# A causal mask moved from matmuls of its own into the contraction, and subtractions of the middle batches moved from VectorE to GpSimd

### Which function is being tuned?

```
x = x + deltanet(layernorm(x))          # a gated scan over tokens, 8 heads of 16, with its own layer norm at the end
x = x + layernorm(x) @ sign(W_ffn).T
x = x + attention(layernorm(x))         # 16 heads of 8 features, rotary q and k, causal
x = x + layernorm(x) @ sign(W_ffn).T

# attention, for each batch and head:
scores = q @ k.T / sqrt(8)
scores = where(key index > query index, lowest float32, scores)
ctx    = softmax(scores) @ v
```

### What was edited?

1. The mask becomes part of the contraction. 48 rows (`MARKS`) are put under the 75 of `qs` and `ks`. Token t of a tile of 128 belongs to row t // 3; the query side holds minus a power of two there, the key side a power of two for every key behind it, with three pairs of powers (`MARK`) for t % 3, so that a key after the query gets -2^24 or less and any other next to nothing. The matmul of the diagonal tile contracts over 123 rows (`K_DIAG`); the other columns of the same group have a matmul of their own, over 72 rows in the maxima and over 75 in attention. The matmuls with the identity go.
2. The rows are made once: 7 short DVE operations, 2 transposes on PE, one ACT copy, and 6 transfers of 48 rows by 8 heads by 512 (bf16), two for each of the 3 places. They stand in batch 0's `maxima` step, on SP behind the load of the third batch's x. PE waits for `marks_in` in the first three stages; the first exp waits for all six, because the rows are made in `pT`.
3. The diagonal matmul of the maxima reads rows 72 to 74 too, which hold the maxima of an older stage. A ninth transfer for each stage writes zeros there (3 rows, in pieces of 128 elements); `N_STACK` grows by 16.
4. In batches 1 to 6 the four subtractions L1469 and L1480 go from DVE to GpSimd, 24 operations of 128x512 in all. On GpSimd they stand among the scan's `spread` and `xe` products and the attention's power.
5. All five orders are written anew. PE has the same steps and one more (1301 letters), DVE 1105 for 1128, POOL 176 for 152.

```
-                            pe.matmul(o, qs[0:K_MAX, f % RING, h, qt * P:(qt + 1) * P], ks[0:K_MAX, f % RING, h, 0:width],
-                                      start=True, stop=False, skip_group_check=True)
-                            mm = pe.matmul(o[:, qt * P:(qt + 1) * P], ident_bf, future_qk,
-                                           start=False, stop=True, skip_group_check=True)
+                            own_tile = slice(qt * P, (qt + 1) * P)
+                            if qt > 0:
+                                pe.matmul(o[:, 0:qt * P], qs[0:K_MAX, f % RING, h, own_tile],
+                                          ks[0:K_MAX, f % RING, h, 0:qt * P], start=True, stop=True, skip_group_check=True)
+                            mm = pe.matmul(o[:, own_tile], qs[0:K_DIAG, f % RING, h, own_tile],
+                                           ks[0:K_DIAG, f % RING, h, own_tile], start=True, stop=True, skip_group_check=True)
...
-                        pe.matmul(o, ks[0:K_ALL, place, h, kt * P:(kt + 1) * P], qs[0:K_ALL, place, h, kt * P:T],
-                                  start=True, stop=False, skip_group_check=True)
-                        mm = pe.matmul(o[:, 0:P], ident_bf, future_kq, start=False, stop=True, skip_group_check=True)
+                        own_tile = slice(kt * P, (kt + 1) * P)
+                        mm = pe.matmul(o[:, 0:P], ks[0:K_DIAG, place, h, own_tile], qs[0:K_DIAG, place, h, own_tile],
+                                       start=True, stop=True, skip_group_check=True)
+                        if kt + 1 < C:
+                            mm = pe.matmul(o[:, P:width], ks[0:K_ALL, place, h, own_tile], qs[0:K_ALL, place, h, (kt + 1) * P:T],
+                                           start=True, stop=True, skip_group_check=True)
...
+                    sp.dma_start(qs[K_MAX:K_ALL, f % RING, :, :].rearrange("p h (c t) -> p (h c) t", t=P), zeros
+                                 ).then_inc(stacked[f % RING], 16)
...
             def maxima(b):
+                if b == 0:
+                    yield
+                    sp.wait_ge(marks_ready, 1)
+                    for place in range(RING):
+                        for side, dst in enumerate((qs, ks)):
+                            sp.dma_start(dst[K_ALL:K_DIAG, place, :, :],
+                                         marks[:, side, :].unsqueeze(1).broadcast_to([MARKS, HH, T])
+                                         ).then_inc(marks_in[place], 16)
...
+                for side in range(2 if residues_aside(b) else 0):
+                    yield
+                    pool.wait_ge(part0, b * 2 + side + 1)
+                    pool.tensor_tensor(rope1[:, side, :], qkf[:, side, :], parts[:, 0, side, :], ALU.subtract).then_inc(res1, 1)
+                for side in range(2 if residues_aside(b) else 0):
+                    yield
+                    pool.wait_ge(part1, b * 2 + side + 1)
+                    pool.tensor_tensor(parts[:, 2, side, :], rope1[:, side, :], parts[:, 1, side, :],
+                                       ALU.subtract).then_inc(part2, 1)
...
+                        if n == 0 and b == 0:
+                            for place in range(RING):
+                                act.wait_ge(marks_in[place], 32)
...
-                for side in range(2):
+                for side in range(0 if residues_aside(b) else 2):
                     yield
                     dve.wait_ge(part0, b * 2 + side + 1)
                     dve.tensor_tensor(rope1[:, side, :], qkf[:, side, :], parts[:, 0, side, :], ALU.subtract).then_inc(res1, 1)
...
+        def residues_aside(b):
+            return 0 < b < B - 1
```

More of the change, by code:

```diff
@@ L258, in hybrid_block @@
         x_in = sem("x_in")
-        ones_in = sem("ones_in")
+        ones_in = [sem("ones_in%d" % place) for place in range(RING)]
         cleared = sem("cleared")
@@ L341, in hybrid_block @@
         stacked = [sem("stacked%d" % place) for place in range(RING)]
+        marks_ps = sem("marks_ps")
+        marks_step = sem("marks_step")
+        marks_ready = sem("marks_ready")
+        marks_in = [sem("marks_in%d" % place) for place in range(RING)]
         max_step = sem("max_step")
@@ L373, in hybrid_block @@
         ident = cst[:, C_ID:C_ID + P]
+        after = cst[:, C_AFTER:C_AFTER + P]
         tri = cst[:, C_TRI:C_TRI + P]
@@ L377, in hybrid_block @@
         ident_bf = cbf[:, 0:P]
-        future_qk = cbf[:, P:2 * P]
         future_kq = cbf[:, 2 * P:3 * P]
@@ L434, in _ @@
             for place in range(RING):
[L435 removed]
+                sp.dma_start(ks[K_MAX:K_ALL, place, :, :], ones[:, 0:HH, :]).then_inc(ones_in[place], 16)
             def norm(b):
@@ L743, in maxima @@
             def maxima(b):
+                if b == 0:
+                    yield
+                    act.wait_ge(marks_ps, 1)
+                    act.activation(marks.rearrange("p s (c t) -> p s c t", c=C),
+                                   ps[0:MARKS, BK_MAX, :].bitcast(BF16)[:, 0:2 * P].rearrange("p (s t) -> p s t", s=2)
+                                   .unsqueeze(2).broadcast_to([MARKS, 2, C, P]), ACT.Copy).then_inc(marks_ready, 1)
                 for f in (2 * b, 2 * b + 1):
@@ L997, in maxima @@
                 banks = max_banks(b)
+                if b == 0:
+                    yield
+                    pe.wait_ge(masks_in, 16)
+                    pe.wait_ge(marks_step, 7)
+                    for side in range(2):
+                        mm = pe.transpose(ps[0:MARKS, BK_MAX, :].bitcast(BF16)[:, side * P:(side + 1) * P],
+                                          marks_tok[:, side, :], ident_bf)
+                    mm.then_inc(marks_ps, 1)
                 for f in (2 * b, 2 * b + 1):
@@ L1484, in maxima @@
             def maxima(b):
+                if b == 0:
+                    yield
+                    dve.wait_ge(consts_in, 16)
+                    unused = slice(len(range(0, P, 3)), MARKS)
+                    dve.tensor_scalar(marks_tok[:, :, unused], ident[:, 0:2 * (MARKS - unused.start)]
+                                      .rearrange("p (s r) -> p s r", s=2), 0.0, None, ALU.mult).then_inc(marks_step, 1)
+                    for k in range(3):
+                        n = len(range(k, P, 3))
+                        for side, (table, mark) in enumerate(((ident, -MARK[2 - k]), (after, MARK[k]))):
+                            to, columns = marks_tok[:, side, 0:n], table[:, k:P:3]
+                            if k == 0:
+                                ins = dve.tensor_scalar(to, columns, mark, None, ALU.mult)
+                            else:
+                                dve.wait_ge(marks_step, 2 * k + 1)
+                                ins = dve.scalar_tensor_tensor(to, columns, mark, to, ALU.mult, ALU.add)
+                            ins.then_inc(marks_step, 1)
                 s = Steps(max_step, b * MAX_STEPS)
```

85 lines of the change are left out of this document (45 added, 40 removed).

### What did one profiled run look like?

The page is one execution under the profiler, slowest core; times in us unless marked ns, Lnnn a source line. Parts: engine busy times, 40 slices in busy tenths (PEclk is TensorE's granted clock), DMA queues, the critical chain, the costliest instruction groups (busy, mean ns, idle before and its releaser), DMA issues.

```text
span 750.9 us, 17433 instructions
## 1 busy us (share of the span) xinstructions
PE 653.8 (87%) x6640; PEld 375.3 (50%) x6670; DVE 563.3 (75%) x1571; ACT 426.4 (57%) x900; POOL 187.8 (25%) x231
## 2 busy tenths in 40 slices
PE   3666767889999999999999999999999998899885
PEld 2334435445554655555646554556555545356333
DVE  4675673788976988899888879896899678768302
ACT  2543642545686558746775568465866563563750
POOL 4241640244043313422134212241243110100000
PEclk9689896599999999999999999999999999999985
DMA  3000026000450044002700161014301340540000
GB/s 107 1 1 1 16 69 101 2 17 2 87 100 1 17 98 89 2 10 66 113 17 24 52 99 29 2 58 76 55 9 56 63 64 17 96 75 3 16 1 14
DMA packets 20934, 32.37 MB, mean 43 GB/s; under 512 B 3178, under 2 KB 18282, under 8 KB 18538
## 3 DMA queue, kind: packets, MB, share of 16 engines
q1 hardware_dynamic: 20850, 31.25, 21.2%
HBM read 22.46 MB, written 8.39 MB: 41 GB/s over the span
## 4 chain that ended last, share of the span: by engine, by line
PE 55%; DVE 24%; issue 8%; ACT 7%; DMA 3%; POOL 2%; SPq 1%; DVEq 0%; ACTq 0%; POOLq 0%
PE ps L1066 8%; PE ps L1021 8%; PE ps L1051 8%; DVE mrow L1491 7%; PE ps L795 5%; PE ps L869 3%; DVE qkf L1460 3%; PE ps L896 3%; PE ps L1053 3%; DVE am L1335 3%; PE ps L1023 2%; PE ps L790 2%; PE ps L916 2%; ACT pT L762 2%; PE ps L905 2%
## 5 line engine op out<-in xcount | busy, mean ns | idle before, releaser
L1491 DVE TENSOR_REDUCE mrow<-ps 128x1 f32<-128x384 f32 (+3 forms) x352 | 221.4, 634 | 78.5 <-PE ps L1023 76.0
L762 ACT ACTIVATE pT<-ps 128x512 f32<-128x512 f32 (+1 forms) x352 | 186.9, 558 | 105.1 <-PE ps L1053 101.6
L1021 PE MATMUL ps<-ks,qs 72*128 72x512 bf16 (+3 forms) x512 | 140.0, 309 | 17.3 <-DVE mrow L1491 14.1
L1051 PE MATMUL ps<-qs,ks 75*128 75x256 bf16 (+3 forms) x512 | 131.5, 305 | 4.1 <-DMA qs<-mT 2.5
L1023 PE MATMUL ps<-cbf 128*128 128x128 bf16 x512 | 101.5, 224 | 0.0
L1066 PE MATMUL ps<-pT,va 128*32 128x512 f32 (+3 forms) x1024 | 96.1, 451 | 5.3 <-ACT pT L762 5.0
L1021 PEld LDWEIGHTS ps<-ks,qs 72*128 72x128 bf16 x512 | 50.3, 99 | 96.0 <-DVE mrow L1491 78.2
L1053 PE MATMUL ps<-cbf 128*128 128x128 bf16 x512 | 98.0, 221 | 0.0
L546 POOL TENSOR_TENSOR spread<-state,cst 128x144 f32<-128x144 f32 x112 | 47.5, 445 | 186.8 <-DVE state L1364 153.2
L1051 PEld LDWEIGHTS ps<-qs,ks 75*128 75x128 bf16 x512 | 50.5, 99 | 76.0 <-ACT pT L762 30.6
L534 POOL TENSOR_TENSOR xe<-lpart,hot 96x1024 bf16<-96x1024 bf16 x32 | 60.3, 1893 | 47.8 <-DVE lpart L1321 47.8
(11 more groups left out here) (189 smaller groups left out, 1092.6 us busy)
## 6 DMA issues: line engine op xcount, KB each, us to landing
ks<-scratch SPq DMA_DIRECT2D x48, 192.0 KB
scratch<-parts SPq DMA_DIRECT2D x48, 128.0 KB, 1.7
qs<-scratch SPq DMA_DIRECT2D x32, 128.0 KB
qs<-scratch SPq DMA_DIRECT2D x16, 192.0 KB
x<-x SPq DMA_DIRECT2D x8, 256.0 KB, 3.1
qs<-scratch SPq DMA_DIRECT2D x32, 64.0 KB
out<-xk SPq DMA_DIRECT2D x8, 256.0 KB, 2.4
qs<-mT SPq DMA_DIRECT2D x48, 8.0 KB
```

The source lines that it names most:

```text
L762: act.activation(pT[:, c0:c0 + m, P_OFF[kt]:P_OFF[kt] + width], ps[:, score_banks(b)[n % len(score_banks(b))], 0:m * width].rearrange("p ( ...
L1021: pe.matmul(o, qs[0:K_MAX, f % RING, h, qt * P:(qt + 1) * P], ks[0:K_MAX, f % RING, h, 0:width], start=True, stop=False, skip_group_check= ...
L1051: pe.matmul(o, ks[0:K_ALL, place, h, kt * P:(kt + 1) * P], qs[0:K_ALL, place, h, kt * P:T], start=True, stop=False, skip_group_check=True)
L1491: dve.tensor_reduce(mrow[:, qt, h0:h0 + m], ps[:, max_banks(b)[n % len(max_banks(b))], 0:m * width].rearrange("p (m k) -> p m k", k=width) ...
```

### How fast was the old version?

| | |
|---|---|
| runs | 754.65, 752.51 and 775.7 us; median 754.65 us |
| profiled execution | 753.01 us |
| its span, first to last instruction | 750.9 us |
| mean granted TensorE clock | 0.941 |
| busy PE / PEld | 653.8 / 375.3 us (87% / 50% of the span) |
| busy DVE / ACT / POOL | 563.3 / 426.4 / 187.8 us (75% / 57% / 25%) |
| L1021 and L1023, maxima on PE | 512 matmuls each |
| L1051 and L1053, scores on PE | 512 matmuls each |

### What was predicted before the run?

PE was taken to bound the middle, with DVE close behind. The terms 33.6 + 4.5 + 2.5 - 1.5 - 2 - 4 = 33.1 us off 753.0 gave 720 us; forecast 708 to 732, wider range 702 to 744.

### Faster or slower?

The kernel now needs 4.4% less time.

The changed kernel took 718.84 us (median of 4 runs) and the kernel before 753.58 beside it: a ratio of 0.956, 95% interval 0.949 to 0.964. The ratio leaves out the longest run of each kernel (729.65 and 775.7 us, over 1.5% above its fastest), so it isn't the quotient of the medians. The prediction was 720. The profiled execution of the changed kernel took 718.73 us, 34.3 less than that of before.

A forecast was written before the change was run, and what follows sets the result against it.

The forecast's parts named there:

- the middle: First reduce of stage 0 to that of stage 12, 472.6 us; forecast to gain 33.6, between 21.9 and 44.8.
- The step of 0.0586 us: PE time per 128-column matmul; 1024 masks gone were to save 60.0 us, 42.5 of it in the middle.
- the zeros: One more transfer issue of some 0.35 us in each stage; priced at 2 us lost, between 0 and 5.
- the late subtractions: Slower subtractions on POOL delay the stack in six batches, 13 us at most; 4 us taken as lost.
- this reading: Two 75 us stretches, DVE 84.4% with PE 97.0% and 88.7% with 89.6%; between them DVE 87.2%, PE 92.2%.
- the rival of POOL's queue: POOL's subtractions wait for ACT copies and hold up the scan's `spread`: 60 us lost, 780 us; chance 0.05.
- The rival's 13 us: DVE and POOL block each other, 0.55 us for each of 24 POOL operations: 729 us; chance 0.12.
- The rival's 746 us: The one-bank loop of the reduces and the stacks set the pace, PE's freed time becomes waiting; chance 0.14.
- The second stretch: First reduce of stage 12 to that of stage 14; gain taken as 4.5 us, from 3.75 (bank) or 8.0 (PE).
- The tail: All behind the first reduce of stage 14; gain taken as 2.5 us, between 0 and 9.6.
- The head: The start, where the mask's rows are made and transferred; 1.5 us lost, between 0 and 4.

The follow-up runs named there:

- short_before: The kernel before with maxima reduces that read the diagonal tile alone: 732.03 us, ratio 0.975.
- masks_left_out: The kernel before without its 1024 mask matmuls and nothing in their place, so part of the computation is left out: 761.06 us, ratio 1.016.
- masks_old_orders: The kernel after with subtractions left on DVE and the orders of before plus one step for the marks: 751.91 us, ratio 1.004.
- short_both_old: The mask in the contraction and subtractions on POOL, in the old orders, with reduces of the diagonal tile alone: 720.77 us, ratio 0.961.
- both_old_orders: The mask in the contraction and the 24 subtractions on POOL, but in the orders of before instead of the new ones: 749.49 us, ratio 0.995.
- short_after: The kernel after with maxima reduces that read the diagonal tile alone: 713.38 us, ratio 0.951.
- residues_on_dve: The kernel after with its 24 subtractions back on DVE, other steps in the new orders: 752.93 us, ratio 1.000.
- spare_dve: The kernel after with 24 spare subtractions added on DVE that wait for nothing and nobody waits for: 737.15 us, ratio 0.984.
- no_zeros: The kernel after without each stage's transfer of zeros, the maxima's diagonal matmul contracting 72 rows: 729.42 us, ratio 0.969.
- zeros_first: The kernel after with the zeros issued ahead of a stage's eight other transfers: 737.16 us, ratio 0.983.

### Why the prediction came out right, and where its reasoning did not

**The bound before.** The prediction took PE as the bound of the middle and DVE as the next one. The runs show two engines that bound it together. 67 us less of DVE alone bring 13.6 us (short_before), 42.5 less of PE alone bring 6.9 (masks_left_out) or none (masks_old_orders): neither engine's time was worth much without the other's. Less of both brings 30.8 even in the old orders (short_both_old). PE is the bound by itself only once DVE is lighter.

**The masks.** The step of 0.0586 us holds in the kernel after, and cutting a matmul in two cost nothing. But busy time fell by 35.3 us in the middle instead of 42.5. The clock takes part of the difference: it is at half for 30.5 us there, and was for 24.0 before, which I estimate at 3 us of busy time (half of 6.5). The rest is not explained.

**The middle.** Forecast were 33.6 less, with 2 for the zeros and 4 for the late subtractions against it: 27.6 net. Measured are 27.1. PE's share of 92.3% is the 92.2% that I read between the earlier trace rows; DVE's is 85.8% instead of 87.2%. But the forecast as added up is 403.8 us of PE's work in 445.0, a share of 90.7%, and measured are 411.1 in 445.5: 7.3 us too little of work stand against 6 us of costs of which the runs show about 1. That the middle came out to 0.5 us is luck. The step that failed is what this reading was taken for, a property of the two engines: that PE's share follows from how full DVE is. With DVE at 82.5% both_old_orders has PE at 89.1%, and masks_old_orders at 84.6% has 88.4%, where the first of the earlier trace rows's two points, 84.4%, goes with 97.0%; short_after, with DVE at 72.8%, has 93.3%. In its place the runs show that the freed time of PE reaches the end only if DVE is relieved too and the orders are fitted to the new lengths: 473.2 us with the mask alone, 474.3 with both edits, 445.5 with the new orders as well. The prediction took the new orders as given and put no price on them.

**The zeros and the subtractions.** The zeros cost about 1 us in the middle, if anything (forecast 2). The subtractions last 1.18 and 1.16 us on POOL, not 1.27; their lateness was not measured by itself. `spread` waits 129.2 us instead of 186.8, so the rival of POOL's queue, 780 us, did not come about.

**DVE and POOL.** The Trainium skill (SBUF — State Buffer, Who interferes with whom) says that a VectorE operation with two SBUF inputs contends with a GpSimd operation that reads SBUF. The runs agree with its sign: in the old orders POOL's subtractions cost DVE 7 to 8 us of the 17 that it was to win (390.3 and 391.2 us busy), in the new ones nothing (382.1), or 2 us with the mask matmuls put back (385.2). The rival's 13 us was thus the right kind of cost, and the order decides it.

**The bank and the stacks.** The rival's 746 us is near what the change gives in the old orders (749.5 and 751.9), by the waits it named. Its mechanism is not a pace of the bank that can't be passed, since the new orders pass it.

**The other stretches.** The terms were mis-sized. The second stretch was to gain 4.5 us and lost 0.9: its clock is 0.92 instead of 1.00. The tail was to gain 2.5 and gained 7.4, at 0.94 instead of 0.87. Neither the mask matmuls put back nor the old orders have the short tail (87.7 us each); residues_on_dve does (743.7 - 661.3 = 82.4). The length goes with the clock: 82.4 and 83.0 us at 0.94, 84.1 at 0.89 (spare_dve), 85.6 at 0.88 (short_after), 87.7 at 0.83 (both_old_orders), 88.7 at 0.81 (no_zeros) and 90.1 at 0.78 (zeros_first), all with the mask in the contraction. So some of the tail's 7.4 us is a clock that kernels with the same work there did not get; whether the change brings it is open. The head was to lose 1.5 and gained 0.4. These miss by 5.4, -4.9 and -1.9 us, and the middle by 0.5: the sum misses the span by 0.9 us because the errors cancel, which is luck too.

### What carries over to other kernels?

A full engine's saved time comes out only as far as the next engine can follow; where both are near their limits (94 and 85% here), an order written out by hand is fitted to the old lengths and must be written anew, or an edit that is good measures as nothing. To price an engine, put work on it that nobody waits for, and take work off it, since the two can differ (0.8 and 0.14 us for each us of DVE here): that says what a busy share, a wait or a share of the chain does not. And look at the granted clock of every stretch before a small difference is explained: here it was worth up to 16 us against an edit that only took work away.

### What did the runs show of the hardware?

Less work on PE can make a kernel slower: without the mask matmuls the granted clock of the last two stretches fell to 0.78 and 0.67, and they took 16.3 us longer. Why no_zeros and masks_left_out lost the clock for longer than the kernel after, which has as little to do, stays open.

Operations of DVE and POOL on SBUF can hold each other up, a DVE operation by more than its own length. In spare_dve the 24 spare subtractions last 0.68 to 1.60 us, and POOL is busy 6.3 us longer than without them. The longest, with POOL beside it:

```profile
342.22 1.17 POOL L608 TENSOR_TENSOR parts<-rope,parts 128x512 bf16<-128x512 f32 x1 [1.26 <-ACT parts L783]
342.33 1.60 DVE L1473 TENSOR_TENSOR spare<-cosT,sinT 128x512 bf16<-128x512 f32 x1
```

POOL's subtraction ends at 343.39, and DVE's 0.54 us later, at 343.93. So the price of DVE's time that spare_dve gives holds a part of this too.
